# A graph network on one core: eight groups of the first gather summed from raw rows fetched during the table stage

## The chip, the cores and the metric

The kernel runs on one core of a Trainium2 chip. The core has TensorE (PE), VectorE (DVE), ScalarE (ACT), GpSimd (POOL) and SyncE (SP), each with its own instruction queue worked off in order, and 16 DMA engines that all queues share. The metric is the device time of one execution in microseconds (us).

## The reference

12,500 nodes with 128 features, 212,500 edges sorted by destination, each with one of 8 types. Two residual layers, each on normalised and rectified rows:

```
h = relu(layernorm(x))
xW = einsum('nd,rde->nre', h, W_rel)                 # 8 products per node
agg = segment_sum(xW[src, edge_type], dst)           # layer 0: gather and sum
h0 = agg + h @ W_self + b_conv
h0 = h + gelu(layernorm(h0))
x = x + h0 + mlp(layernorm(h0))                      # 128 -> 512 -> 128
h = relu(layernorm(x))
xt = h @ W.T + bias                                  # layer 1: attention over the edges
alpha = softmax over edges of one dst of leaky_relu(a_src[src] + a_dst[dst])
x = x + segment_sum(xt[src] * alpha, dst)
```

Sums commute with the products of layer 0: for a destination, the sum over edges of `h[src] @ W_rel[type]` equals the sum over types r of `(sum of h[src] over its edges of type r) @ W_rel[r]`.

## The kernel before

**Table stage.** For each of 98 blocks of 128 nodes: rows of x are normalised (DVE statistics, ACT L609), transposed (PE L1417), multiplied by the eight matrices (PE L1423, L1424), evicted into one of two buffers (DVE L878, ACT L619) and stored by SP (L405) to `rel_table` in DRAM. POOL prepares the edge lists early and then waits for `tables_ready` (L499).

**First gather stage.** The edges lie in 104 groups of 2048, and `G` has four slots, one group each. For a group POOL issues 16 indirect DMAs (`gather`, L502), one for each chunk of 128 edges, each fetching 128 rows of 512 bytes from `rel_table`. A slot is gathered again when ACT has put its next indices in place (`idx_ready`) and PE has used its rows (`agg_done`). PE sums a group with 16 matmuls of a one-hot tile by the gathered rows (`add_edges`, L1465); DVE adds the sums to `agg` (L1008) and makes the one-hot tile of the group after the next (`pick_group`, 2048 columns, L994, its key in PSUM).

Beside it runs the dense work, in batches of four blocks ("quads"). Batch n goes with groups 4n+8 to 4n+11, two groups of batches behind the gathers. In program order on DVE: group step, own-node product added (L1105), first statistics; group step, affine (L1054, L1055); group step, second norm (L1065 to L1067 and statistics); group step, third norm (L1075 and statistics); result (L1087, L1088). PE: group sum, own-node product (L1531, L1536); two group sums; MLP (`forward`: L1489, L1494, L1500); group sum; projection (`project`: L1489, L1522). A group step on DVE waits for that group's sum on PE, ACT's norms wait for DVE's statistics, PE's transposes for ACT. The 23 batches are one loop on each engine, and POOL's gathers are a loop of four groups, with the first four groups written out ahead of it.

**Attention stage.** Another 104 groups are gathered from `xt_table`, with softmax over the edges; it is the same program in both kernels.

Of the kernel before, what the change touches and what calls it, by code (L numbers as in the profile page):

```python
# [27 lines left out]
FIRST_TURN = 2  # L28
XT = D + HEADS
# [14 lines left out]
LAST = E - (GROUPS - 1) * GROUP  # L44
EVEN = (GROUPS - 1) // 16 * 16
# [99 lines left out]
def build(nc, x, src, dst, typ, W_rel, W_self, b_conv, g1, b1n, g2, b2n, W1, b1, W2, b2,  # L145
# [4 lines left out]
    x_mid = dram("x_mid", (P, BLOCKS, D))  # L150

    ctx = ExitStack()
    with ctx:
# [23 lines left out]
        x_res = sb("x_res", [P, BLOCKS + SPARE, D])  # L177
# [16 lines left out]
        here = sb("here", [1, 1], i32)  # L194

# [54 lines left out]
        typ_flat = g_flat[0:GROUPS, 2 * R * D + 4 * D:2 * R * D + 4 * D + GROUP]  # L250
# [11 lines left out]
        xw = g_flat[:, 0:2 * R * D].rearrange("p (s n) -> p s n", s=2)  # L262
        hs = g_flat[:, 2 * R * D:2 * R * D + 2 * D].rearrange("p (s n) -> p s n", s=2)
        hT = g_flat[:, 2 * R * D + 2 * D:2 * R * D + 4 * D].rearrange("p (s n) -> p s n", s=2)
# [34 lines left out]
        rest_key = banks[7][:, 3 * D + 2 * CHUNKS:3 * D + 3 * CHUNKS]  # L299
        picks = [onehot[:, :, :], m_flat[:, 0:CHUNKS * P].rearrange("p (a b) -> p a b", b=P)]  # L300
# [9 lines left out]
        s_store = [sem("s_store0"), sem("s_store1")]  # L310
# [5 lines left out]
        oh_ready, agg_done, c_group = (sem(n) for n in ("oh_ready", "agg_done", "c_group"))  # L316
        again_free, again_idx, again_gathered = sem("again_free"), sem("again_idx"), sem("again_gathered")
# [16 lines left out]
        fin_done, s_out, c_fin = sem("fin_done"), sem("s_out"), sem("c_fin")  # L334

# [49 lines left out]
        def _(sp):  # L385
# [4 lines left out]
            sp.dma_start(rows[:, 0, :], b_conv.rearrange("(o d) -> o d", o=1).to_broadcast([P, D])).then_inc(s_rows, 16)  # L390
            sp.wait_ge(s_edges_set, 3)
# [6 lines left out]
            for k in range(2):  # L398
                sp.sem_inc(s_store[k], 16)
            with sp.Fori(0, BLOCKS // 2) as i:  # L400
                for s in range(2):
                    b = i * 2 + s
                    sp.wait_ge(xwA_sb, b + 3)
                    sp.wait_ge(xwB_sb, b + 3)
                    sp.dma_start(rel_table.rearrange("(n r) e -> n (r e)", r=R)[bass.ds(b * P, P), :],  # L405
                                 xw[:, s, :]).then_inc(s_store[s], 16)
            for s in range(2):
                sp.wait_ge(s_store[s], 16 * (BLOCKS // 2) + 16)
# [3 lines left out]
            def store_quad(n, lo):  # L412

                sp.wait_ge(mid_ready, n + 1)
                sp.dma_start(x_mid[:, bass.ds(lo, QUAD), :], X[:, :, :]).then_inc(s_mid, 16)
                sp.wait_ge(xt_sb, n + 1)
                sp.dma_start(xt_table.rearrange("(b p) k -> p b k", p=P)[:, bass.ds(lo, QUAD), :], xt_sbuf[:, :, :]).then_inc(s_xt, 16)

            store_quad(0, first_of(0))
            sp.wait_ge(s_mid, 16)  # L420
            sp.wait_ge(s_xt, 16)
            with sp.Fori(1, AHEAD) as n:
                store_quad(n, first_of(n))
# [35 lines left out]
        def _(pool):  # L459
# [44 lines left out]

            pool.wait_ge(tables_ready[0], 1)
# [10 lines left out]
            with pool.Fori(0, (MAIN - SLOTS) // SLOTS) as i:  # L516
                for s in range(SLOTS):
                    first_gather(i * SLOTS + s + SLOTS, s)
            for gr in range((MAIN // SLOTS) * SLOTS, MAIN):
                first_gather(gr, gr % SLOTS)  # L520
# [41 lines left out]
        def _(act):  # L562
# [49 lines left out]
            def evict_high(b, j, pair):  # L612

                s = j % 2
                act.wait_ge(hT_ps, b + 1)
                norm(b + 2, s)
                act.wait_ge(xwB_ps, b + 1)
                act.wait_ge(s_store[s], pair * 16 + 16)
                a.copy(xw[:, s, 512:R * D], banks[2 + 3 * s][:, :]).then_inc(xwB_sb, 1)  # L619
# [6 lines left out]
            for i in range(ROUNDS):  # L626
                for j in range(WIDE):
                    if j == WIDE - 2 and i + 1 < ROUNDS:
                        act.wait_ge(h_norm, i + 2)
                    evict_high(i * WIDE + j, j, i * (WIDE // 2) + j // 2)  # L630
# [40 lines left out]
            def forward(n):  # L671
# [4 lines left out]
                for c in range(H // P):  # L676
                    act.wait_ge(up_ps, n * (H // P) + c + 1)
                    a.activation(hid[:, c % 2, :], banks[1 + c % 2][:, :], ACT.Gelu, bias=b1col[:, c:c + 1]).then_inc(up_sb, 1)
# [8 lines left out]
            idx_of = lambda n, s: next_indices(0, n * SLOTS + LAG * SLOTS + s, s, n * (16 * CHUNKS) + 16 * CHUNKS * (LAG + 1))  # L687
# [8 lines left out]

            def repeat_indices(repeated):
# [7 lines left out]
            def quad_scalar(n, lo, last, own):  # L705
# [9 lines left out]
                first_norm(n, lo)  # L715
                if not last:
                    idx_of(n, 1)
                first_gelu(n)
                if not last:
                    idx_of(n, 2)  # L720
                forward(n)
# [3 lines left out]
                if not last:  # L725
                    idx_of(n, 3)
                third_norm(n)

            quad_scalar(0, 0, False, True)
            with act.Fori(1, AHEAD - 1) as n:  # L730
                quad_scalar(n, first_of(n), False, True)
# [55 lines left out]
        def _(dve):  # L787
# [87 lines left out]
            def evict_low(b, s, pair):  # L875
                dve.wait_ge(xw_ps, b + 1)
                dve.wait_ge(s_store[s], pair * 16 + 16)
                v.tensor_copy(xw[:, s, 0:512], banks[1 + 3 * s][:, :]).then_inc(xwA_sb, 1)  # L878

            def low_round(i, j, turns, more, last):  # L880
# [4 lines left out]
                evict_low(i * WIDE + j, j % 2, i * (WIDE // 2) + j // 2)  # L885
# [193 lines left out]
            def quad_out(n, lo):  # L1079
# [4 lines left out]
                for h in range(2):  # L1084
                    both = banks[4 - h][:, 0:2 * (XT + HEADS)].rearrange("p (j k) -> p j k", k=XT + HEADS)
# [7 lines left out]
            def group_step(g, k, more):  # L1093
# [3 lines left out]
                if more:  # L1097
                    pick_group(c, g + 2, k)

# [7 lines left out]

            dve.wait_ge(agg_set, ROUNDS)
            with dve.Fori(0, LAG) as i:
                for s in range(SLOTS):  # L1110
                    group_step(i * SLOTS + s, s % 2, True)
# [43 lines left out]
            def quad_vector(n):  # L1155

                g = n * SLOTS + LAG * SLOTS
                last = isinstance(n, int) and n == AHEAD - 1
# [4 lines left out]
                quad_first(n, first_of(n))  # L1163
                group_step(g + 1, 1, not last)
                quad_affine(n)
# [4 lines left out]
                else:  # L1170
                    group_step(g + 3, 1, True)
                quad_third(n)
# [4 lines left out]
            quad_vector(0)  # L1177
            with dve.Fori(1, AHEAD - 1) as n:
                quad_vector(n)
            quad_vector(AHEAD - 1)  # L1180
# [222 lines left out]
        def _(pe):  # L1403
# [88 lines left out]
            def up(c):  # L1492

                t.matmul(banks[1 + c % 2][:, :], w1[:, c * P:(c + 1) * P], tT, start=True, stop=True).then_inc(up_ps, 1)  # L1494
# [22 lines left out]
            def project(n):  # L1517
# [3 lines left out]
                for j in range(QUAD):  # L1521
                    ins = t.matmul(banks[4 - j // 2][:, (j % 2) * (XT + HEADS):(j % 2 + 1) * (XT + HEADS)], tT[:, j * P:(j + 1) * P], wx[:, :],  # L1522
# [3 lines left out]
            def self_tensor(m, count):  # L1526

                pe.wait_ge(self_rows, m * QUAD + count)
                pe_stop(pe)
# [17 lines left out]

            def quad_tensor(n):

                landed = lambda s: (gathered[0][s], n * (16 * CHUNKS) + 16 * CHUNKS * (LAG + 1))  # L1550
# [115 lines left out]
```

## Time and profile before

| | us |
|---|---|
| median of 3 runs | 4537.03 (4535.65 to 4538.61) |
| profiled execution | 4538.96 |
| its span | 4537.2 |
| table stage, to POOL's first gather | 238.5 |
| attention stage, from about | 2408 |
| busy: PE / DVE / ACT / POOL | 2522.5 / 2525.4 / 603.7 / 3203.0 |

In a timeline a row has its start, its length, engine, line, operation, output and inputs, and in brackets the idle time ahead of it and what ended that. DVE's and PE's rows of a batch are to be read together: a bracket on DVE that names a PE line is a wait for a group's sum.

### The profile page before, as it was taken

The numbers are of one execution on the slowest core, as the hardware profiler recorded it, in microseconds if no ns is written. First come the engines' busy times: TensorE is split into PE (matmuls) and PEld (weight loads), VectorE is DVE, ScalarE is ACT, GpSimd is POOL, SyncE is SP. The second block draws the span as 40 slices with busy tenths as digits, with TensorE's granted clock in tenths as the row PEclk, the third lists the DMA queues.
The fourth block names the chain that finished last, engine by engine and source line by source line (L and its number), as shares of the span: only waits on it lengthen the run. The fifth ranks groups of instructions, "written<-read, shape, count | busy, mean of one in ns | idle before, by whom it ended". The sixth has DMA issues, their size and how long they took to land.

```text
span 4537.2 us, 52809 instructions
## 1 busy us (share of the span) xinstructions
PE 2522.5 (56%) x13901; PEld 2115.9 (47%) x13902; DVE 2525.4 (56%) x6772; ACT 603.7 (13%) x1536; POOL 3203.0 (71%) x3372
## 2 busy tenths in 40 slices
PE   7933354444444444344434676666666666666665
PEld 2423344343433434343433565555555555555655
DVE  5651333333333333333334777777777777777777
ACT  4500111111111111111121000000000000000000
POOL 1067777777777777777755777777777777777774
PEclk9966666766766666666666877877877777777777
DMA  7722222222222222222213222222222222222221
GB/s 255 268 66 53 58 60 59 57 62 57 61 57 59 60 57 62 57 60 59 57 49 103 55 56 59 56 57 59 57 59 56 57 59 57 59 57 57 59 57 43
DMA packets 170459, 312.57 MB, mean 69 GB/s; under 512 B 58980, under 2 KB 100108, under 8 KB 169615
## 3 DMA queue, kind: packets, MB, share of 16 engines
q0 software_dynamic: 107008, 222.77, 20.4%
q1 hardware_dynamic: 47810, 81.58, 5.0%
q10 hardware_dynamic: 15490, 6.87, 0.6%
q14 instruction: 138, 1.13, 0.1%
q8 instruction: 13, 0.21, 0.0%
HBM read 239.51 MB, written 71.49 MB: 69 GB/s over the span
## 4 chain that ended last, share of the span: by engine, by line
POOL 68%; issue 23%; DMA 3%; DVE 2%; PE 2%; ACT 1%; POOLq 0%; DVEq 0%; SPq 0%; ACTq 0%
POOL G L502 68%; DMA rel_table<-G 2%; DVE G L878 0%; PE bank L1423 0%; PE bank L1424 0%; PE quad L1423 0%; PE quad L1494 0%; PE quad L1424 0%; DMA G<-xt_table,idx 0%; PE bank L1465 0%; PE quad L1500 0%; ACT agg L634 0%; DMA x_res<-in_x 0%; ACT A L652 0%; DVE stats L793 0%
## 5 line engine op out<-in xcount | busy, mean ns | idle before, releaser
L502 POOL DMA_INDIRECT G<-rel_table,idx x1680 | 1602.5, 954 | 724.7 <-issue 511.2
L502 POOL DMA_INDIRECT G<-xt_table,idx x1664 | 1579.7, 949 | 545.6 <-issue 544.7
L1008 DVE SCALAR_TENSOR_TENSOR agg<-bank,sel,agg 128x128 f32 x208 | 64.0, 348 | 1072.2 <-PE bank L1465 1070.6
L1585 PEld LDWEIGHTS quad<-ident,top 128*128 128x128 f32 x3328 | 557.3, 262 | 132.3 <-issue 127.9
L1585 PE MATMUL quad<-ident,top 128*128 128x128 f32 x3328 | 558.9, 347 | 69.7 <-DVEq L1221 69.3
L1613 PE MATMUL bank<-M,onehot 128*128 128x132 f32 x3328 | 463.6, 297 | 182.8 <-DVE M L1270 182.8
L1613 PEld LDWEIGHTS bank<-M,onehot 128*128 128x128 f32 x3328 | 429.4, 206 | 214.6 <-issue 214.6
L1465 PE MATMUL bank<-G,onehot 128*128 128x128 f32 x1664 | 277.2, 344 | 389.8 <-DMA G<-rel_table,idx 385.5
L1465 PEld LDWEIGHTS bank<-G,onehot 128*128 128x128 f32 x1664 | 273.3, 261 | 394.5 <-issue 394.5
L1601 PE MATMUL bank<-Z,w_all 128*128 128x8 f32 x832 | 172.1, 335 | 475.9 <-issue 470.0
L1601 PEld LDWEIGHTS bank<-Z,w_all 128*128 128x128 f32 x832 | 165.3, 295 | 493.1 <-issue 493.1
L1489 PE MATMUL quad<-ident,A 128*128 128x128 f32 x200 | 54.3, 427 | 565.4 <-ACT A L652 565.4
L1465 PE MATMUL bank<-G,M 128*128 128x128 f32 x1664 | 262.8, 333 | 126.6 <-DMA G<-rel_table,idx 124.7
L1465 PEld LDWEIGHTS bank<-G,M 128*128 128x128 f32 x1664 | 256.2, 247 | 133.1 <-issue 133.1
L1489 PEld LDWEIGHTS quad<-ident,A 128*128 128x128 f32 x200 | 35.7, 216 | 573.6 <-issue 573.6
L1270 DVE TENSOR_TENSOR M<-G,bank 128x256 f32<-128x256 f32 (+2 forms) x312 | 252.7, 861 | 18.4 <-DVE onehot L1264 18.4
L1234 DVE TENSOR_REDUCE tops<-quad 128x4 f32<-128x2048 f32 x104 | 238.3, 2292 | 30.0 <-DVE Z L1231 19.6
L1264 DVE TENSOR_TENSOR onehot<-iota,bank 128x2048 f32<-128x2048 f32 x104 | 237.9, 2287 | 5.3
L1580 PE MATMUL quad<-ident,w_all 128*128 128x512 bf16 x416 | 187.8, 604 | 16.9 <-DVEq L1210 16.9
L746 ACT ACTIVATE fade<-fade_arg 128x8 f32<-128x8 f32 x104 | 21.7, 209 | 1138.1 <-DVEq L1245 1138.1
L1494 PE MATMUL quad<-Y,w 128*128 128x512 f32 x200 | 146.3, 849 | 16.9 <-ACT Y L669 16.9
L1500 PEld LDWEIGHTS quad<-w,w_all 128*128 128x128 f32 x800 | 119.9, 218 | 52.9 <-issue 33.3
(319 smaller groups left out, 3323.6 us busy)
## 6 DMA issues: line engine op xcount, KB each, us to landing
rel_table<-G SPq DMA_DIRECT2D x98, 512.0 KB, 2.7
G<-rel_table,idx POOLq DMA_INDIRECT x1680, 2.5
G<-xt_table,idx POOLq DMA_INDIRECT x1664, 7.2
xt_table<-w_all SPq DMA_DIRECT2D x25, 264.0 KB, 3.3
x_mid<-X SPq DMA_DIRECT2D x25, 256.0 KB, 2.0
out<-A SPq DMA_DIRECT2D x24, 256.0 KB
x_res<-in_x ACTq DMA_DIRECT2D x12, 448.0 KB, 4.8
x_res<-x_mid SPq DMA_DIRECT2D x3, 1792.0 KB, 15.0
```

The lines of the kernel that those rows point to most:

```text
L502: g.indirect_dma_start(out=G[:, s, c, 0:width], out_offset=None, in_=table, in_offset=bass.IndirectOffsetOnAxis(ap=idx[:, s, c:c + 1], axi ...
L1234: c.step(v.tensor_reduce(tops[:, :], quad[:, :].rearrange("p (j h e) -> p h j e", j=RUNS, h=HEADS), AX.XY, ALU.max))
L1264: v.tensor_tensor(onehot[:, :, :], iota1[:, :].rearrange("p (o e) -> p o e", o=1).to_broadcast([P, CHUNKS, P]), pick_key[:, k, :].rearrang ...
L1270: v.tensor_tensor(M[:, lo:hi, :, 0:HC], G[:, s, lo:hi, 0:D].rearrange("p c (h k) -> p c h k", h=HEADS), banks[7][:, lo * HEADS:hi * HEADS] ...
L1465: ins = t.matmul(banks[5 + k][:, 0:D], picks[k][:, c, :], G[:, s, c, 0:D], start=(c == 0), stop=(c == CHUNKS - 1))
L1489: ins = t.transpose(banks[0][:, j * P:(j + 1) * P], A[:, j, :], ident[:, :])
L1494: t.matmul(banks[1 + c % 2][:, :], w1[:, c * P:(c + 1) * P], tT, start=True, stop=True).then_inc(up_ps, 1)
L1500: ins = t.matmul(banks[3][:, j * D:(j + 1) * D], hid[:, c % 2, j * P:(j + 1) * P], w2[:, c, :], start=(c == 0 and j == 0), stop=(c == H // ...
L1580: t.matmul(banks[j][:, :], miss[:, k, j, :], ident4[:, :, :].rearrange("p h e -> p (h e)"), start=True, stop=False)
L1585: ins = t.matmul(banks[j][:, hd * P:(hd + 1) * P], top[:, j, hd:hd + 1].to_broadcast([P, P]), ident[:, :], start=False, stop=(hd == HEADS ...
L1601: ins = t.matmul(banks[5][:, j * 2 * HEADS:(j + 1) * 2 * HEADS], hit[:, j, :], Z[:, 1:3, :].rearrange("p a h -> p (a h)"), start=True, sto ...
L1613: ins = t.matmul(banks[6][:, 0:XT], onehot[:, c, :], M[:, c, :, :].rearrange("p h k -> p (h k)"), start=(c == 0), stop=(c == CHUNKS - 1))
```

## The change

Eight groups (15, 23, ..., 71; `EARLY_GROUPS`) are left out of the first gather. Their raw rows of x are fetched by POOL in the table stage, four chunks at a time through five staging buffers, and POOL stores them to `early_rows` in DRAM. In the gather stage SP loads them back in four pieces of four chunks for each group. DVE computes a piece's statistics, ACT normalises it in place, DVE makes two one-hot tiles of 128x512 for each chunk (destination by type; four types each, two buffers), and PE multiplies the rows by them into two banks, over all 16 chunks. Then ACT copies the two banks out and PE multiplies them by the eight matrices, which SP has loaded into the group's unused slot. The first of two batches works off pieces 0 and 1, the second pieces 2 and 3 and the final products, in the place of the group's sum. Besides, the table stage has four store buffers (`STORES`) instead of two, the batch loops and POOL's gather loop are written out, and some banks are renamed, with a wait of the own-node product for the previous batch's result (`xt_sb`).

```
+EARLY = 8
+EARLY_STEP = 2 * SLOTS
+EARLY_FIRST = EARLY_STEP + SLOTS * LAG - 1
+EARLY_GROUPS = range(EARLY_FIRST, EARLY_FIRST + EARLY * EARLY_STEP, EARLY_STEP)
 ...
 # SP
+            def load_rows(m, piece):
+                k = m * PIECES + piece
+                if k > 1:
+                    sp.wait_ge(hot_used, (k - 1) * 2 * QUAD)
+                sp.dma_start(early_raw[:, k % 2, :, :], early_rows[m, :, piece * QUAD:(piece + 1) * QUAD, :]).then_inc(rows_ready[k % 2], 16)
 ...
 # POOL, ahead of tables_ready
+            def fetch_rows(i):
+                k = i % STAGES
+                if i >= STAGES:
+                    pool.wait_ge(stage_out[k], i // STAGES * 16)
+                for c in range(QUAD):
+                    g.indirect_dma_start(out=stage[k][:, c, :], out_offset=None, in_=x, ...).then_inc(stage_in[k], 16)
+            def keep_rows(i):
+                k = i % STAGES
+                pool.wait_ge(stage_in[k], (i // STAGES + 1) * 16 * QUAD)
+                g.dma_start(early_rows[i // 4, :, i % 4 * QUAD:i % 4 * QUAD + QUAD, :], stage[k]).then_inc(stage_out[k], 16)
+            for i in range(EARLY * 4):
+                fetch_rows(i)
+                if i:
+                    keep_rows(i - 1)
+            keep_rows(EARLY * 4 - 1)
             pool.wait_ge(tables_ready[0], 1)
 ...
-                gather(rel_table, s, D, gathered[0][s])
+                if gr not in EARLY_GROUPS:
+                    gather(rel_table, s, D, gathered[0][s])
 ...
 # DVE
+            def early_hots(m, piece):
+                for i in range(2 * QUAD * piece, 2 * QUAD * (piece + 1)):
+                    h = i % 2
+                    if i > 1:
+                        dve.wait_ge(hot_used, m * 2 * CHUNKS + i - 1)
+                    v.tensor_tensor(hots[h], iota1[:, :].rearrange("p (o e) -> p o e", o=1).to_broadcast([P, 4, P]),
+                                    early_key[:, i // 2, 4 * h:4 * h + 4].rearrange("p (r o) -> p r o", o=1).to_broadcast([P, 4, P]), ALU.is_equal).then_inc(hot_ready, 1)
 ...
                 quad_first(n, first_of(n))
+                if m is not None and n % 2 == 0:
+                    early_keys(m)
+                    early_rows_stats(m, 0)
+                if m is not None and n % 2:
+                    early_hots(m, 2)
+                    early_rows_stats(m, 3)
                 group_step(g + 1, 1, not last)
+                if m is not None:
+                    early_hots(m, n % 2 * 3)
+                if m is not None and n % 2 == 0:
+                    early_rows_stats(m, 1)
                 quad_affine(n)
                 group_step(g + 2, 0, not last)
                 quad_second(n, first_of(n))
 ...
                     group_step(g + 3, 1, True)
+                if m is not None and n % 2 == 0:
+                    early_hots(m, 1)
+                    early_rows_stats(m, 2)
                 quad_third(n)
 ...
 # PE
+            def early_products(m, piece):
+                k = m * PIECES + piece
+                for c in range(QUAD * piece, QUAD * (piece + 1)):
+                    pe.wait_ge(early_ready, m * CHUNKS + c + 1)
+                    for h in range(2):
+                        pe.wait_ge(hot_ready, m * 2 * CHUNKS + 2 * c + h + 1)
+                        ins = t.matmul(banks[2 + 2 * h][:, :], early_raw[:, k % 2, c % QUAD, :], hots[h].rearrange("p r d -> p (r d)"), start=(c == 0), stop=(c == CHUNKS - 1))
+                        ins.then_inc(hot_used, 1)
+            def early_sums(m, k):
+                pe.wait_ge(oh_ready, EARLY_GROUPS[m] + 1)
+                pe.wait_ge(early_sb, m * 2 + 2)
+                pe.wait_ge(w_back, m * 16 + 16)
+                for q in range(R):
+                    ins = t.matmul(banks[5 + k][:, 0:D], early_sum[:, q * D:(q + 1) * D], w_rel[:, q * D:(q + 1) * D], start=(q == 0), stop=(q == R - 1))
+                ins.then_inc(agg_done, 1)
 ...
                 self_tensor(n, QUAD)
 ...
+                if m is not None and n % 2:
+                    early_products(m, 2)
                 for s in range(1, SLOTS - 1):
                     add_edges(g + s, s, s % 2, landed(s))
+                    if m is not None and s == 1:
+                        early_products(m, n % 2 * 3)
                 forward(n)
 ...
+                elif m is not None and n % 2:
+                    early_sums(m, 1)
                 else:
                     add_edges(g + SLOTS - 1, SLOTS - 1, 1, landed(SLOTS - 1))
+                if m is not None and n % 2 == 0:
+                    early_products(m, 1)
                 project(n)
```

(`stats_steps`, four BN_STATS, four BN_AGGR and fourteen short steps, is the helper that a piece's statistics share with the batch's own.)

DVE, in the second batch of a pair, from the second group's sum to the affine step (`iota` is the table 1 to 128, `rows` and `agg` on the left hold the two one-hot buffers). Before:

```order
L1008 SCALAR_TENSOR_TENSOR agg<-bank,sel,agg 128x128
L999 CAST bank<-nkey_all 128x16 [waits c_group]
L994 TENSOR_TENSOR M<-iota,bank 128x2048 [waits c_group]
L1054 TENSOR_TENSOR A<-A,bank 128x512 [waits norm1_done]
L1055 TENSOR_TENSOR A<-A,bank 128x512 [waits c_dense]
```

Of the change:

```order
L1131 SCALAR_TENSOR_TENSOR agg<-bank,sel,agg 128x128
L1249 TENSOR_TENSOR agg<-iota,agg 128x512 [waits c_group,hot_used]
L1249 TENSOR_TENSOR rows<-iota,agg 128x512 [waits hot_used]
L1249 TENSOR_TENSOR agg<-iota,agg 128x512 [waits hot_used]
L1249 TENSOR_TENSOR rows<-iota,agg 128x512 [waits hot_used]
L1249 TENSOR_TENSOR agg<-iota,agg 128x512 [waits hot_used]
L1249 TENSOR_TENSOR rows<-iota,agg 128x512 [waits hot_used]
L1249 TENSOR_TENSOR agg<-iota,agg 128x512 [waits hot_used]
L1249 TENSOR_TENSOR rows<-iota,agg 128x512 [waits hot_used]
L1177 TENSOR_TENSOR A<-A,bank 128x512 [waits norm1_done]
L1178 TENSOR_TENSOR A<-A,bank 128x512 [waits c_dense]
```

Eight one-hot tiles, each waiting for an earlier product on PE, have moved between the group's sum and the affine step, and the pick of an early group has gone.

PE, in the second batch of a pair, from the second group's sum to the third's (`early_raw` holds the normalised rows). Before:

```order
L1465 MATMUL bank<-G,M 128x128 [waits oh_ready]
L1465 MATMUL bank<-G,M 128x128 x15
L1462 REGISTER_ALU [waits gathered0_2]
L1465 MATMUL bank<-G,onehot 128x128 [waits oh_ready]
L1465 MATMUL bank<-G,onehot 128x128 x15
```

Of the change:

```order
L1630 MATMUL bank<-G,M 128x128 x15
L1722 MATMUL quad<-agg,early_raw 128x512 [waits hot_ready,early_ready]
L1722 MATMUL bank<-rows,early_raw 128x512 [waits hot_ready]
L1722 MATMUL quad<-agg,early_raw 128x512 [waits hot_ready,early_ready]
L1722 MATMUL bank<-rows,early_raw 128x512 [waits hot_ready]
L1722 MATMUL quad<-agg,early_raw 128x512 [waits hot_ready,early_ready]
L1722 MATMUL bank<-rows,early_raw 128x512 [waits hot_ready]
L1722 MATMUL quad<-agg,early_raw 128x512 [waits hot_ready,early_ready]
L1722 MATMUL bank<-rows,early_raw 128x512 [waits hot_ready]
L1630 MATMUL bank<-G,onehot 128x128 [waits gathered0_2,oh_ready]
```

Eight products that wait for DVE's tiles stand in PE's queue ahead of the third group's sum.

POOL, in the table stage, from the last of its preparations (`in_x` is x in DRAM; A, Y and X serve as staging buffers). Before:

```order
L494 MEMSET am 128x99x4 [waits s_pool]
L495 AFFINE_SELECT ident<-ident 128x512
L497 AFFINE_SELECT later<-later 128x128
L502 DMA G<-rel_table,idx 128x128 [waits tables_ready0,idx_ready0]
L502 DMA G<-rel_table,idx 128x128 x15
```

Of the change:

```order
L574 AFFINE_SELECT ident<-ident 128x512
L576 AFFINE_SELECT later<-later 128x128
L592 DMA early_raw<-in_x,early_idx 128x128 [waits early_set]
L592 DMA early_raw<-in_x,early_idx 128x128 x7
L599 DMA early_rows<-early_raw 128x512 [waits stage_in0]
L592 DMA A<-in_x,early_idx 128x128 x4
L599 DMA early_rows<-early_raw 128x512 [waits stage_in1]
L592 DMA Y<-in_x,early_idx 128x128 x4
L599 DMA early_rows<-A 128x512 [waits stage_in2]
```

128 fetches and 32 stores now stand in POOL's queue ahead of the first gather from the tables.

## Rows read from the trace of the kernel before

**Rows 1.** The page, part 4: the chain that ended last, by engine.

```profile
POOL 68%; issue 23%; DMA 3%; DVE 2%; PE 2%; ACT 1%; POOLq 0%; DVEq 0%; SPq 0%; ACTq 0%
```

**Rows 2.** Stages: length, PE, PEld, DVE, ACT, POOL busy, PE clock, DMA share, GB/s.

```profile
0.00:238.50 238.50, 193.87 (x522) 83.43 (x523) 150.84 (x554) 109.27 (x211) 20.86 (x28) 0.99 0.73 260
...
479.50:2242.70 1763.20, 803.63 (x4312) 692.66 (x4312) 629.71 (x2047) 303.34 (x704) 1334.50 (x1408) 0.68 0.22 59
```

**Rows 3.** Timeline of POOL: start, length, line, operation, idle before.

```profile
41.58 0.29 POOL L497 TENSOR_SCALAR_AFFINE_SELECT later<-later 128x128 f32<-128x128 f32 x1
238.55 1.17 POOL L502 DMA_INDIRECT G<-rel_table,idx  x1 [196.68 <-SPq L409]
...
479.53 1.25 POOL L502 DMA_INDIRECT G<-rel_table,idx  x1 [0.31 <-issue]
...
1039.44 1.25 POOL L502 DMA_INDIRECT G<-rel_table,idx  x1 [0.30 <-issue]
...
2242.68 1.26 POOL L502 DMA_INDIRECT G<-rel_table,idx  x1 [0.30 <-issue]
```

**Rows 4.** Waits of PE from 480 to 2240 us: total, times, longest.

```profile
PE bank L1465 <- DMA G<-rel_table,idx: 368.8, 44, 14.4
```

**Rows 5.** Timeline of DVE, one batch of the first gather stage.

```profile
1000.41 0.61 DVE L1008 SCALAR_TENSOR_TENSOR agg<-bank,sel,agg 128x128 f32 x2 [3.05 <-PE bank L1465]
...
1001.39 2.29 DVE L994 TENSOR_TENSOR onehot<-iota,bank 128x2048 f32<-128x2048 f32 x1
...
1007.41 0.68 DVE L135 BATCH_NORM_STATS2 stats<-agg 128x6 f32 x3 [0.25 <-DVE agg L1105]
...
1011.54 0.16 DVE L142 SCALAR_TENSOR_TENSOR shift<-mv,rstd 128x4 f32<-128x4 f32 x1
1015.81 0.62 DVE L1008 SCALAR_TENSOR_TENSOR agg<-bank,sel,agg 128x128 f32 x2 [4.11 <-PE bank L1465]
...
1019.72 0.69 DVE L1055 TENSOR_TENSOR A<-A,bank 128x512 f32<-128x512 f32 x1
1036.01 0.61 DVE L1008 SCALAR_TENSOR_TENSOR agg<-bank,sel,agg 128x128 f32 x2 [15.61 <-PE bank L1465]
...
1039.19 0.68 DVE L1065 TENSOR_TENSOR Y<-Y,A 128x512 f32<-128x512 f32 x1
1040.00 0.69 DVE L1066 TENSOR_TENSOR X<-x_res,Y 128x512 f32<-128x512 f32 x1
...
1082.10 0.61 DVE L1008 SCALAR_TENSOR_TENSOR agg<-bank,sel,agg 128x128 f32 x2 [3.27 <-PE bank L1465]
```

**Rows 6.** Timeline of PE in the same batch.

```profile
1009.72 5.82 PE L1465 MATMUL bank<-G,M 128*128 128x128 f32 x32 [3.50 <-DMA G<-rel_table,idx]
1029.71 6.05 PE L1465 MATMUL bank<-G,onehot 128*128 128x128 f32 x32 [14.17 <-DMA G<-rel_table,idx]
...
1049.46 3.78 PE L1494 MATMUL quad<-Y,w 128*128 128x512 f32 x4 [0.67 <-ACT Y L669]
...
1054.74 1.10 PE L1494 MATMUL quad<-Y,w 128*128 128x512 f32 x2
...
1059.37 3.74 PE L1465 MATMUL bank<-G,M 128*128 128x128 f32 x32
```

**Rows 7.** Timeline of PE in the table stage, one block's two products.

```profile
200.38 1.02 PE L1423 MATMUL quad<-w_all,G 128*128 128x512 f32 x2
201.24 1.02 PE L1424 MATMUL quad<-w_all,G 128*128 128x512 f32 x2
```

**Rows 8.** The page, part 6: issues of the gathers, median us to landing.

```profile
G<-rel_table,idx POOLq DMA_INDIRECT x1680, 2.5
```

**Rows 9.** Timeline of SP's queue, a direct transfer's issue.

```profile
0.79 0.45 SPq L380 DMA_DIRECT2D x_res<-in_x  x1
```

**Rows 10.** DMA queues: whole span (page, part 3), then the table stage alone.

```profile
q0 software_dynamic: 107008, 222.77, 20.4%
...
q1 hardware_dynamic: 16736, 55.05, 61.7%
```

More of the change, by code:

```diff
@@ L28 @@
 FIRST_TURN = 2
+STORES = 4
+STORE_W = STORES * R * D
 XT = D + HEADS
@@ L334, in build, with early_of, landed_of @@
         fin_done, s_out, c_fin = sem("fin_done"), sem("s_out"), sem("c_fin")
+        def early_of(n):
+            return n // 2 if n // 2 < EARLY else None
+        def landed_of(gr):
+            return 16 * CHUNKS * len([k for k in range(gr % SLOTS, gr + 1, SLOTS) if k not in EARLY_GROUPS])
         def turns_of(b):
@@ L396, in _ @@
                 sp.dma_start(tile[GROUPS - 1:GROUPS, 0:LAST], arr[full:E].rearrange("(g e) -> g e", g=1)).then_inc(s_edges, 16)
-            for k in range(2):
+            for k in range(STORES):
                 sp.sem_inc(s_store[k], 16)
[L400 to L406, printed above, removed]
@@ new lines, in load_weights, with store_quad_early @@
+            def load_weights(m):
+                sp.wait_ge(agg_done, EARLY_GROUPS[m] - SLOTS + 1)
+                sp.dma_start(w_rel.rearrange("p (r e) -> p r e", r=R), W_rel.rearrange("r d e -> d r e")).then_inc(w_back, 16)
+            def store_quad_early(n, m):
+                if n % 2 == 0:
+                    for piece in range(3):
+                        load_rows(m, piece)
+                store_mid(n, first_of(n))
+                if n % 2 == 0:
+                    load_rows(m, 3)
+                store_xt(n, first_of(n))
+                if n % 2 == 0:
+                    load_weights(m)
@@ L424, in _ @@
+            for k in range(STAGES):
+                sp.wait_ge(stage_out[k], 16 * len(range(k, EARLY * 4, STAGES)))
+            for n in range(AHEAD):
+                if n // 2 < EARLY:
+                    store_quad_early(n, n // 2)
+                else:
+                    store_quad(n, first_of(n))
+                if n == 0:
+                    sp.wait_ge(s_mid, 16)
+                    sp.wait_ge(s_xt, 16)
             sp.wait_ge(s_mid, 16 * AHEAD)
@@ L1171, in quad_vector @@
                     group_step(g + 3, 1, True)
+                if m is not None and n % 2 == 0:
+                    early_hots(m, 1)
+                    early_rows_stats(m, 2)
                 quad_third(n)
@@ L1175, in quad_vector @@
                 quad_out(n, first_of(n))
-            quad_vector(0)
-            with dve.Fori(1, AHEAD - 1) as n:
+            for n in range(AHEAD):
                 quad_vector(n)
-            quad_vector(AHEAD - 1)
             n = load_redo_count(dve)
@@ L1561, in quad_tensor @@
                     add_listed()
+                elif m is not None and n % 2:
+                    early_sums(m, 1)
                 else:
                     add_edges(g + SLOTS - 1, SLOTS - 1, 1, landed(SLOTS - 1))
+                if m is not None and n % 2 == 0:
+                    early_products(m, 1)
                 project(n)
-            with pe.Fori(0, AHEAD - 1) as n:
+            for n in range(AHEAD):
                 quad_tensor(n)
-            quad_tensor(AHEAD - 1)
             n = load_redo_count(pe)
```

153 lines of the change are left out of this document (111 added, 42 removed).

## The prediction

> **What bounds the kernel now.** I read the page's chain first, then the stages, then the timelines of one dense batch. By the chain POOL's gathers are the path: 68% of it is POOL, whose work there is the gather line L502, and another 23% is time in which an engine waits for nothing that the profile shows [rows 1]. A table by stage places that: a table stage up to 238.5 us, in which POOL is busy for 20.86 us only, and a first gather stage, in whose steady part POOL starts 1408 gathers in 1763.2 us, 1.252 us each [rows 2]. POOL's own timeline shows no gap but 0.3 us of issue between gathers [rows 3]. A group is 16 gathers, 20.04 us; a dense batch consumes four groups, so it comes round every 80.15 us, and two batches every 160.3.
>
> But what else would pace this stage? In the steady part PE waits for a landed gather twice in each batch, 368.8 us in 44 waits [rows 4], or 16.8 us per batch. PE, ACT and DVE work in order through one chain (group sums, own-node product, three norms, MLP, projection, then the next batch), so with gathers that never are late a batch takes 80.15 - 16.8 = 63.4 us. The one batch that I use below agrees: 81.7 us from one first group sum to the next [rows 5], with waits of 3.50 and 14.17 us in it [rows 6], leaves 64.0. The room beside the gathers is therefore 16.8 us a batch, 33.6 us a pair, and not the half of PE and DVE that their busy shares suggest.
>
> **The change part by part.** Of every two batches one group (of eight) is no longer gathered in this stage: 16 x 1.252 = 20.0 us of POOL, 160 us for all eight. If POOL kept the pace, a pair would take 140.3 us. The chain has then 140.3 - 2 x 63.4 = 13.5 us per pair for what is added to it. What is added, in DVE's order:
>
> *One piece's statistics*: the same steps as the batch's own, from 1007.41 to 1011.54 + 0.16, 4.3 us [rows 5]. Four a group.
> *One piece's eight one-hot tiles with eight products.* A tile is a DVE operation of 128x512, 0.69 us [rows 5]; a product is a 128x512 f32 matmul of two records. At the lower clock two of them took 3.78 us; later in the same batch one took 1.10 [rows 6], and in the table stage, at a granted clock of 0.99, they start 0.86 us apart [rows 2, 7]. The tiles have two buffers, so the eighth waits for the sixth product. PE has been idle ahead of most pieces, as it was ahead of the 3.78 row, so I take two products at 1.89 and four at 1.0: 0.8 + 3.8 + 4.0 + 0.7 = 9.3 us of DVE; all fast it is 0.8 + 6 x 0.86 + 0.7 = 6.7, all slow 12.8.
>
> In the first batch of a pair, with times after 1000 in the rows and no late gather, DVE would come to its second group step at 15.81 - 3.50 = 12.3 and to the third at 36.01 - 3.50 - 14.17 = 18.3. Now keys (two operations of 128 columns, 0.31 each by L1008, 0.6) and statistics stand between 11.7 and the second step: 16.6, and its 3.2 us end at 19.8. Then a piece and statistics, 13.6, stand ahead of the affine step's 1.4: 34.8, which is when the third step begins. That is 16.5 late. Another 13.6 stand between the fourth group step and the third norm, where PE has nothing else to give the chain. Sum 30.1.
>
> In the second batch a piece (to 21.0) and statistics (to 25.3) stand ahead of the second step. PE's products end 1.1 after the tiles and the group's own matmuls come behind them in its queue, 4.0 us at the higher clock (3.74 in [rows 6]): 26.1, step at 26.4. It is 2.2 shorter, as no pick is made for an early group: 27.4. The next piece ends at 36.7, its products at 37.8, the third group's at 41.8, the step begins at 42.1 instead of 18.3, 23.8 late. The early sum is 8 matmuls in place of 16, 1.9 back. Sum 21.9.
>
> A pair then takes 2 x 63.4 + 52.0 = 178.8 us, 18.5 more than now; eight pairs, 148 us. POOL is late nowhere in them: its seven groups need 140.
>
> *The lead.* While the chain is the bound, POOL has all four slots full when a batch begins. Now the second group of a batch lands 9.3 us after the first group sum (1009.72 against 1000.41 [rows 5, 6]); two more groups, 40.1, less the 2.5 us that a gather takes to land [rows 8], and POOL begins with the next batch 46.9 us after that sum. In the changed kernel it begins at that sum. After the eighth pair the chain runs at 63.4 instead of 80.15 for three batches until that is used: -47 us. It cannot be more, since it is bounded by the four slots.
>
> *The table stage.* POOL is free from 41.9 us, less a little for the two added loads ahead of the edge lists, and waits for the tables until 238.55 [rows 3]. 128 gathers at 1.252 are 160 us. The 32 stores by POOL are not in the trace of before: by the nearest rows between 0.45 us (a direct transfer's issue on SP) and 1.25 (a gather's slot), 14 to 40 us [rows 9]. POOL is through between 216 and 245. The 16 DMA engines are busy for 0.73 of 238.5 us, 174 [rows 2]. To it come the gathers, 20.4% x 16 engines x 4537 us / 3344 = 4.43 engine-us each, so 35 us, and 8.4 MB of stores at the rate of the q1 row (55.05 MB in 61.7% of 238.5), 22 us [rows 10]. 231 us of work at the 0.9 that busy slices reach is 257. Against it, four store buffers instead of two take away part of the waits for stores. Bounds -20 and +60, I take +20, nearest to the DMA sum.
>
> The loops that are written out cost nothing by my count: POOL's first four groups are written out already and run at the same slot. The new wait of the own-node product for the batch before has passed when its rows are ready.
>
> Sum, from the profiled execution (4538.96 us, span 4537.2; the median of the runs is 4537.03, so nothing lies between them): 4539 + 148 - 47 + 20 = 4660 us.
>
> **Rivals.**
> 1. *The work hides and POOL keeps the pace* (faster). For it: PE is busy for 46% and DVE for 36% of the steady part [rows 2], and 20 us a pair is what they would gain. Against it: the room is 13.5 us and 52 come. Its price: 4539 - 160 + 20 = 4399. One-hot tiles with both inputs in SBUF would add to it: in each batch one gather that begins under L1065 or L1066 (1039.19, both inputs in SBUF) takes 1.25 instead of 0.94 and ends with them, 22 further times from 479.53 to 2242.68 [rows 3, 5], while the 2.29 us pick with its key in PSUM delays none. 32 tiles of 0.69 us cover 18 gathers of a group, 18 x 0.31 = 5.7 us, 46 in all: 4445.
> The Trainium skill (SBUF - State Buffer, "Who interferes with whom") says that a tensor_tensor did not stall DMA, inferring that it takes only the shared pair's read side while descriptors are written; by it the rival would stay at 4399, and the row at 1039.44 speaks against it for a gather, which reads its indices.
> 2. *The chain bounds, but with cheap pieces.* All pieces at 6.7: 10.4 less per pair, 168.4, and 4539 + 65 - 47 + 20 = 4577. Break-even is a pair of 163.7 us; that needs the group products at the higher clock throughout and the statistics hidden behind PE as well. At 160 a pair: 4510.
> 3. *PE stays at the lower clock*: pieces of 12.8, 14 more per pair, 4772. For it: the granted clock of 0.68 in this stage. Against it: it rises within each MLP, and PE gets more to do.
> 4. *The table stage fills the DMA engines* and ends 60 us later: 4700.
>
> **How the numbers follow.** My forecast 0.64, rival 1 0.04, rival 2 0.13 above break-even (slower) and 0.09 below it (faster), which the keys and short waits that I rounded make possible, rival 3 and 4 together 0.10. A change within 0.2% (9 us) can't be told from none: 0.03 of rival 2 falls there, and the rest counts as slower: faster 0.12, same 0.03, slower 0.85. The range reaches from 4555 (just under all pieces fast) to 4770 (rival 3).
>
> **What would show it.** In the profile after, POOL should wait for group sums in each pair of the first 16 batches, DVE's waits for PE ahead of a group's sum should shrink, and PE should no longer wait for gathers there, with pairs some 179 us apart; behind them three batches near 63 us, then 80. The table stage should end near 258 with the DMA share above 0.85. Pairs of 140 us with POOL never waiting would prove me wrong; pairs of 179 with a time below 4540 would say that the lead or the table stage was misjudged.

## The result, and the profile after

The changed kernel takes 4600.69 us (median of 4 runs, 4598.05 to 4601.45), the kernel before 4536.34 (4535.41 to 4538.61) beside it: 1.0141 times, 95% interval 1.0125 to 1.0157. It is slower, as forecast, by 64 us instead of 121. The profiled execution took 4601.45 us, its span 4599.7.

I read the page first, the chain that ended last by engine:

```profile
POOL 40%; issue 14%; DVE 3%; PE 2%; DMA 1%; ACT 1%; POOLq 0%; DVEq 0%; ACTq 0%; SPq 0%
```

POOL's share of the chain was 68% [rows 1]. The shares now add up to 61%: the chain's list starts at about 1772 us, at one of the last early tiles and its product, and it says nothing on what came before, where most of the change lies. That is read from stages: the table stage, the steady pairs, and the batches behind the sixteenth. The columns are those of [rows 2].

```profile
0.00:233.00 233.00, 193.08 (x522) 86.22 (x523) 154.70 (x555) 108.36 (x209) 160.93 (x189) 0.97 0.95 339
437.00:1700.00 1263.00, 704.26 (x3160) 466.87 (x3160) 660.78 (x2233) 253.59 (x598) 833.21 (x851) 0.77 0.22 60
1834.00:2353.00 519.00, 241.61 (x1370) 206.81 (x1369) 200.10 (x651) 96.74 (x225) 392.78 (x415) 0.69 0.23 60
```

The table stage fills the DMA engines (0.95 instead of 0.73 busy). In the steady pairs the engines that compute are busier, at a granted clock of 0.77 instead of 0.68 [rows 2]; POOL does fewer gathers in longer time. Who waits there for whom changed sides. First two of POOL's waits between 437 and 1834 us, then two of PE's (total, times, longest):

```profile
POOL G L581 <- PE bank L1630: 176.4, 9, 27.1
POOL G L581 <- ACT idx L743: 32.4, 22, 4.3
...
PE quad L1722 <- DVE agg L1249: 184.0, 32, 11.9
...
PE bank L1630 <- DMA G<-rel_table,idx: 11.2, 1, 11.2
```

PE's waits for gathers, two in every batch before [rows 4], are down to one in all, and POOL waits for group sums instead. To place the 64 us I followed one marker through both traces: DVE's own-node add, which comes once in a batch. Start, length, engine, line. The kernel before, batches 0, 16 and 23:

```profile
438.52 0.68 DVE L1105 TENSOR_TENSOR agg<-agg,quad 128x512 f32<-128x512 f32 x1
...
1729.87 0.69 DVE L1105 TENSOR_TENSOR agg<-agg,quad 128x512 f32 x1 [2.77 <-PE quad L1536]
...
2288.87 0.69 DVE L1105 TENSOR_TENSOR agg<-agg,quad 128x512 f32<-128x512 f32 x1 [0.27 <-PE quad L1536]
```

The changed kernel, the same three:

```profile
432.47 0.68 DVE L1257 TENSOR_TENSOR agg<-agg,quad 128x512 f32<-128x512 f32 x1
...
1834.05 0.69 DVE L1257 TENSOR_TENSOR agg<-agg,quad 128x512 f32<-128x512 f32 x1 [0.43 <-PE quad L1703]
...
2353.60 0.69 DVE L1257 TENSOR_TENSOR agg<-agg,quad 128x512 f32<-128x512 f32 x1 [0.58 <-PE quad L1703]
```

- before the pairs: 432.47 - 438.52 = -6.0 us (forecast +20);
- eight pairs: 1401.6 against 1291.3, +110.2 (forecast +148);
- the seven batches behind them: 519.6 against 559.0, -39.5 (forecast -47).

The sum is +64.7; the spans differ by 62.5. The pairs and the lead came out smaller than forecast, the table stage with the other sign; the sequence is the one that was forecast. One pair in DVE's timeline of the changed kernel, first batch (steps of group sums are L1131, one-hot tiles L1249):

```profile
1134.08 0.61 DVE L1131 SCALAR_TENSOR_TENSOR agg<-bank,sel,agg 128x128 f32 x2 [4.09 <-PE bank L1630]
...
1144.41 0.68 DVE L143 BATCH_NORM_STATS2 agg<-early_raw 128x6 f32<-128x128 f32 x3 [0.17 <-DVE agg L1232]
...
1149.67 0.61 DVE L1131 SCALAR_TENSOR_TENSOR agg<-bank,sel,agg 128x128 f32 x2 [0.98 <-DVE early_shift L150]
...
1152.73 0.68 DVE L1249 TENSOR_TENSOR agg<-iota,agg 128x512 f32<-128x512 f32 x1
...
1155.64 0.69 DVE L1249 TENSOR_TENSOR agg<-iota,agg 128x512 f32<-128x512 f32 x1 [1.63 <-PE quad L1722]
...
1161.88 0.69 DVE L1249 TENSOR_TENSOR rows<-iota,agg 128x512 f32<-128x512 f32 x1 [0.16 <-PE bank L1722]
1162.49 0.67 DVE L143 BATCH_NORM_STATS2 agg<-early_raw 128x6 f32<-128x128 f32 x3
...
1168.47 0.61 DVE L1131 SCALAR_TENSOR_TENSOR agg<-bank,sel,agg 128x128 f32 x2 [0.18 <-issue]
...
1226.82 0.61 DVE L1131 SCALAR_TENSOR_TENSOR agg<-bank,sel,agg 128x128 f32 x2 [3.58 <-PE bank L1630]
...
1250.95 0.61 DVE L1131 SCALAR_TENSOR_TENSOR agg<-bank,sel,agg 128x128 f32 x2 [1.34 <-PE bank L1630]
...
1264.34 0.61 DVE L1131 SCALAR_TENSOR_TENSOR agg<-bank,sel,agg 128x128 f32 x2 [3.76 <-PE bank L1630]
...
1308.38 0.61 DVE L1131 SCALAR_TENSOR_TENSOR agg<-bank,sel,agg 128x128 f32 x2 [3.89 <-PE bank L1630]
```

The first batch takes 1226.82 - 1134.08 = 92.7 us (forecast 93.5), the second 81.6 (85.3). The third step comes 34.4 us behind the first in the first batch (34.8), 37.5 in the second (42.1).

### The profile page after: what moved, and what is told of

Read it like the earlier page. It is cut to its first block, busy times and chain, and to the rows that moved or that the text cites. A ratio compares the mean times of both kernels' runs of the same rounds, so it can differ in the third digit from the quotient of the medians.

```text
span 4599.7 us, 51772 instructions
## 1 busy us (share of the span) xinstructions
PE 2713.3 (59%) x14285; PEld 2114.1 (46%) x14286; DVE 2796.4 (61%) x7733; ACT 660.1 (14%) x1678; POOL 3252.2 (71%) x3404
## 4 chain that ended last, share of the span: by engine, by line
POOL 40%; issue 14%; DVE 3%; PE 2%; DMA 1%; ACT 1%; POOLq 0%; DVEq 0%; ACTq 0%; SPq 0%
POOL G L581 40%; DMA G<-xt_table,idx 1%; PE bank L1630 0%; PE quad L1659 0%; DVE w L1418 0%; PE quad L1665 0%; ACT A L753 0%; DVE edge L1421 0%; DVE w L1383 0%; PE quad L1654 0%; PE quad L1687 0%; DVE top L1385 0%; DVE stats L143 0%; DVE var L129 0%; DVE rstd L131 0%
## 5 line engine op out<-in xcount | busy, mean ns | idle before, releaser
L581 POOL DMA_INDIRECT G<-rel_table,idx x1552 | 1512.5, 975 | 693.2 <-issue 462.8
L1131 DVE SCALAR_TENSOR_TENSOR agg<-bank,sel,agg 128x128 f32 x208 | 63.7, 346 | 773.2 <-PE bank L1630 636.6
L1630 PE MATMUL bank<-G,onehot 128*128 128x128 f32 x1664 | 242.6, 315 | 144.8 <-DMA G<-rel_table,idx 140.4
L1630 PEld LDWEIGHTS bank<-G,onehot 128*128 128x128 f32 x1664 | 241.3, 233 | 154.2 <-issue 154.1
L1722 PE MATMUL quad<-agg,early_raw 128*128 128x512 f32 x256 | 170.0, 752 | 184.8 <-DVE agg L1249 184.0
L1630 PE MATMUL bank<-G,M 128*128 128x128 f32 x1408 | 188.4, 299 | 81.5 <-DMA G<-rel_table,idx 79.7
L1630 PEld LDWEIGHTS bank<-G,M 128*128 128x128 f32 x1408 | 184.4, 215 | 87.6 <-issue 87.6
L1722 PEld LDWEIGHTS quad<-agg,early_raw 128*128 128x128 f32 x256 | 49.1, 225 | 271.0 <-issue 258.0
```

The costliest lines, as they stand in the source:

```text
L581: g.indirect_dma_start(out=G[:, s, c, 0:width], out_offset=None, in_=table, in_offset=bass.IndirectOffsetOnAxis(ap=idx[:, s, c:c + 1], axi ...
L1131: c.beside(v.scalar_tensor_tensor(row, banks[5 + k][:, 0:D], sel[:, w, bass.ds(g, 1)], row, ALU.mult, ALU.add))
L1630: ins = t.matmul(banks[5 + k][:, 0:D], picks[k][:, c, :], G[:, s, c, 0:D], start=(c == 0), stop=(c == CHUNKS - 1))
L1722: ins = t.matmul(banks[2 + 2 * h][:, :], early_raw[:, k % 2, c % QUAD, :], hots[h].rearrange("p r d -> p (r d)"), start=(c == 0), stop=(c ...
```

## The experiments

All kernels ran beside the kernel before: 4534.82 us for e1 to e4, 4535.71 for e5 to e7. My theory was that the added work lengthens the chain of a batch past POOL's pace. The rivals: (A) the written-out loops or the renamed banks cost the time; (B) the one-hot tiles, with both inputs in SBUF, slow POOL's gathers, and POOL still paces; (C) the time is lost by the fetch and its transfers, not by the later work.

**e1, nothing early.** Four store buffers and loops written out stay; no group is early.

```diff
-EARLY_GROUPS = range(EARLY_FIRST, EARLY_FIRST + EARLY * EARLY_STEP, EARLY_STEP)
+EARLY_GROUPS = ()
...
-            return n // 2 if n // 2 < EARLY else None
+            return None
```

> The change without its early groups: all 104 groups are gathered, no rows are fetched, kept or worked off; four store buffers and written-out loops stay. Chain theory (the added DVE and PE steps lengthen the batch): batches are 80.15 us as before, the table stage ends at 206 to 233 us with nothing added to its DMA, so 4505 to 4532 us. Rival A (the loss comes from the written-out loops or renamed banks): slower than 4537, up to 4600.

4527.83 us, ratio 0.9983 (0.9973 to 0.9992). Rival A falls: batches are 80 us apart as before. POOL's first gather from the tables, here, comes 23 us before that of [rows 3]:

```profile
215.50 1.17 POOL L579 DMA_INDIRECT G<-rel_table,idx  x1 [172.72 <-SPq L451]
```

Four buffers alone are worth 23 us to the table stage. Of these only 7 reach the end: the last gather for attention starts 22 us earlier (4470.99 against 4493.33), but the span then lasts 55.4 us more instead of 43.9. e2 and e5 have 57.2 and 43.3 us there, so it isn't the buffers as such. The page's chain of e1, by engine:

```profile
POOL 41%; DVE 28%; issue 22%; PE 5%; DVEq 3%; DMA 1%; ACT 0%; POOLq 0%; ACTq 0%; SPq 0%
```

DVE has 28% of it in e1 and 30% in e2, and 2% to 6% in every other run: in these two the attention stage ends by DVE's work, which runs behind the gathers. Why it does so there is open.

**e2, groups skipped.** The eight groups are fetched and kept, and nothing is done with them; their share of the sums is missing from the output.

```diff
-                if m is not None:
-                    early_hots(m, n % 2 * 3)
-                if m is not None and n % 2 == 0:
-                    early_rows_stats(m, 1)
```

(and likewise the loads, the other pieces, statistics, relu and products)

> The change with the early groups skipped by POOL and fetched in the table stage, but without their later work: no loads, statistics, tiles or products, and the early group's sum is eight products of the matrices with themselves, so the output lacks these groups. Chain theory: POOL paces again, pairs 140 us, 4537 - 160 - 6 = 4371 us. Rival A (loops, banks): above 4400. Rival B (POOL is slowed by DVE operations with two SBUF inputs in the tiles): also 4371, since the tiles are gone; e3 tells B apart.

4381.34 us, ratio 0.9661 (0.9645 to 0.9677). Rival C falls, and A again: with fetch and stores, and without the later work, pairs take 140.0 us (batches 2 to 16: (1575.97 - 596.16) / 7), seven groups of POOL. The time is 10 us above what I wrote, with 13 us more behind the last gather than before. POOL paces again; DVE's own-node add of batches 2 and 16, and PE's waits for gathers (437 to 1700 us):

```profile
596.16 0.68 DVE L1244 TENSOR_TENSOR agg<-agg,quad 128x512 f32<-128x512 f32 x1
...
1575.97 0.69 DVE L1244 TENSOR_TENSOR agg<-agg,quad 128x512 f32<-128x512 f32 x1
...
PE bank L1604 <- DMA G<-rel_table,idx: 211.5, 28, 14.7
```

**e3, statistics behind the second norm.** They stand in the gap in which DVE waits for the MLP; pieces stand two in each batch as they did in the second one.

```diff
                 quad_second(n, first_of(n))
+                for m_of, piece in stats_of(n):
+                    if piece == 0:
+                        early_keys(m_of)
+                    early_rows_stats(m_of, piece)
```

> The change with the same work, but all four statistics of a group stand behind the second norm, where DVE waits 15 to 17 us for the MLP, and the first batch has its two pieces where the second has them. Chain theory: the second batch keeps 81 us (its group product on PE ends after the statistics anyway), the first becomes 81 + 1.8 (a whole group sum) + 2.2 (a pick) = 85 instead of 93: pair 166 instead of 174, 4600 - 64 = 4537 us. Rival B (POOL slowed by the tiles): 4600, since tiles and gathers are as many. Rival A: 4600.

4548.3 us, ratio 1.0027 (1.0017 to 1.0036). Pairs take 87.8 + 82.6 or 79.6 us, 167 to 171, some 5 us less than in the changed kernel. Statistics and pieces moved together, so how much of this the gap hides is not shown apart. Rival B falls: with as many tiles and gathers the time drops by 52 us, and POOL doesn't pace, as it still waits for sums, 126.7 us in six waits between 437 and 1834. The time is 11 us above what I wrote, since I had set the pair at 166.

**e4, two store buffers.** As the changed kernel, with `STORES = 2`.

> The change with two store buffers in the table stage as before. If the four buffers paid for the added DMA work: the first gather from the tables begins near 257 us instead of 233, 4625 us. If the DMA engines had room anyway: 233 to 238, 4600 to 4605.

4640.2 us, ratio 1.0231 (1.0214 to 1.0248). The first gather from the tables, and the table stage (columns of [rows 2]):

```profile
273.17 1.01 POOL L581 DMA_INDIRECT G<-rel_table,idx  x1 [46.68 <-SPq L451]
...
0.00:273.00 273.00, 205.31 (x522) 85.91 (x523) 152.99 (x554) 108.57 (x209) 160.51 (x188) 0.96 0.84 289
```

With e1 this makes four cases: the added fetch delays the tables by 273.17 - 238.55 = 34.6 us with two buffers and 233.00 - 215.50 = 17.5 with four; four buffers gain 23.1 without the fetch and 40.2 with it. The pairs are those of the changed kernel.

**e5, one piece in every batch.** Five groups, each spread over four batches; one piece where the second batch had its second one, statistics as in e3.

```diff
-EARLY = 8
-EARLY_STEP = 2 * SLOTS
+EARLY = 5
+EARLY_STEP = 4 * SLOTS
...
                 group_step(g + 1, 1, not last)
                 if m is not None:
-                    early_hots(m, n % 2 * 3)
...
+                    early_hots(m, n % 4)
```

> Five early groups instead of eight, each spread over four dense batches with one piece in every batch, in the place of the second batch's second piece; the statistics stand behind the second norm, where e3 had them. Chain theory: a batch without late gathers takes 63.4 us, a piece adds 8.5 to 10 (e3's pairs of 167 to 170 us held four), so 72 to 73.5 us, while POOL gathers fifteen groups in four batches, 300.6 us or 75.2 a batch: POOL paces, batches 0 to 20 come some 75 to 76 us apart instead of 80.7, PE still waits for gathers and POOL does not wait for sums. About 4538 - 100 + 10 for gathers that tiles delay, with the table stage as before or some us earlier: 4415 to 4450 us. Rival (any piece costs more than the room, since it always stands in the chain and the banks 2 and 4 or the loops add to it): batches stay above 80 us and the time at 4530 or more.

4445.42 us (4442.9 to 4449.09), ratio 0.9802 (0.9786 to 0.9818): faster than both kernels. From batch 4 to batch 20 a batch takes 76.0 us, near POOL's 75.2. POOL's gathers and PE's waits for them from 437 to 1700 us:

```profile
L581 POOL DMA_INDIRECT G<-rel_table,idx x996 | 960.9, 965 | 303.6 <-issue 302.0 <-ACT idx L743 0.9 <-PE bank L1622 0.6
...
PE bank L1622 <- DMA G<-rel_table,idx: 77.2, 18, 12.2
```

POOL waits for sums for 0.6 us in this stretch, and little room (77.2 us in 17 batches) is left beside its gathers. So the trade that lost with four pieces in two batches wins with four in four.

**e6, statistics only**, and **e7, pieces only**. e6 leaves out tiles, products and the early sums (the product with W_rel takes other data); e7 leaves out statistics and relu, so that products take the rows as fetched.

```diff
e6
-                if m is not None:
-                    early_hots(m, n % 2 * 3)
...
-                    if m is not None and s == 1:
-                        early_products(m, n % 2 * 3)
e7
-                if m is not None and n % 2 == 0:
-                    early_rows_stats(m, 1)
...
-                if m is not None:
-                    early_rows_scalar(m, n % 2 * 3)
```

> The changed kernel with loads, keys, statistics and relu of the early rows, without the one-hot tiles, their products and the copy of the sums (the product with W_rel takes other data in place of the sums). By the working of the prediction the statistics alone put off the chain by 11.5 us in the first batch of a pair and by about 0 in the second: 126.8 + 12 = 139 us a pair, at or just under POOL's 140.3. So pairs of 140 to 143 us and 4373 to 4400 us in all, near e2's 4381. Rival (statistics carry half of the added time, as their four places stand in the chain with the whole 4.4 us and the landing of their rows): 126.8 + 24 = 151 us a pair, some 4440 us.

> The changed kernel with loads, keys, one-hot tiles, products and sums, without statistics and relu (products take the raw rows as fetched). Measured pairs of 174.1 less some 12 us of statistics: 162 us, 4538 + 8 x 0.6 - 40 for the lead - 6 = 4507 us; by my own terms 166.8 a pair, 4546. Rival (statistics and ACT's relu carry half): pairs of 150 us and 4420 to 4450.

e6 takes 4368.04 us, ratio 0.963 (0.9614 to 0.9646), e7 4522.51, ratio 0.9971 (0.9961 to 0.9982). Their gathers from 437 to 1700 us, e6 and then e7, with DVE's own-node add of e7's batches 2 and 16:

```profile
L581 POOL DMA_INDIRECT G<-rel_table,idx x1008 | 956.7, 949 | 307.1 <-issue 306.2 <-ACT idx L743 0.6 <-PE bank L1624 0.3
```

```profile
L581 POOL DMA_INDIRECT G<-rel_table,idx x888 | 873.8, 984 | 389.9 <-issue 283.7 <-PE bank L1619 104.3 <-ACT idx L743 1.8
...
611.43 0.69 DVE L1251 TENSOR_TENSOR agg<-agg,quad 128x512 f32<-128x512 f32 x1 [0.83 <-PE quad L1692]
...
1757.33 0.69 DVE L1251 TENSOR_TENSOR agg<-agg,quad 128x512 f32<-128x512 f32 x1
```

With statistics alone POOL paces: pairs of 140.3 us and no time lost, so by themselves they are hidden. (e6 ends 13 us below e2, which does less: the pairs are alike, and e6 has 43.0 us behind its last gather where e2 has 57.2.) With pieces alone POOL waits for sums, 104.3 us there, and pairs take 163.7 us (batches 2 to 16: (1757.33 - 611.43) / 7), 23 above POOL's pace. Against the changed kernel's 174.1, statistics and ACT's normalising cost another 10.4 us a pair, once the pieces have used up the room. Both rivals on record fall: the statistics add nothing by themselves, where half of the added time was their price, and the pieces alone do not stay at 150 us a pair. e7's end came 15 us above what I wrote, 14 of it from pairs of 163.7 instead of 162.

## Why the prediction was right, and where its size was off

**The direction and the chain: right, the size not.** The sum was +121 us and the spans differ by 62.5: of the 58.5 us between them the pairs are 38 and the table stage 26, and the lead, smaller than forecast, takes 7.5 back. That the time lies nearest to rival 2's 4577 is chance, since its condition, all products fast, did not hold. POOL's gathers were the bound, POOL lost it to the chain of group sums, norms and MLP, and the gathers saved were worth nothing there. e2 and e7 show it from both sides: without the later work POOL paces at 140.0 us a pair, with tiles and products alone POOL waits for PE.

**The pair: 178.8 forecast, 174.1 measured; its base of 63.4 us a batch was too high.** Eight times 4.7 is the 38 us between +148 and +110. I took a batch of 80.15 us and subtracted the 16.8 that PE waits for gathers. What a batch takes with no late gather is seen in the changed kernel itself, behind the eighth pair. Two of its batches in DVE's timeline, first steps:

```profile
1830.48 0.61 DVE L1131 SCALAR_TENSOR_TENSOR agg<-bank,sel,agg 128x128 f32 x2 [4.03 <-PE bank L1630]
...
1891.14 0.61 DVE L1131 SCALAR_TENSOR_TENSOR agg<-bank,sel,agg 128x128 f32 x2 [4.73 <-PE bank L1630]
...
1950.60 0.61 DVE L1131 SCALAR_TENSOR_TENSOR agg<-bank,sel,agg 128x128 f32 x2 [3.43 <-PE bank L1630]
```

60.7 and 59.5 us, 60.1 on average. PE in the first of them:

```profile
1833.73 3.74 PE L1630 MATMUL bank<-G,M 128*128 128x128 f32 x32
1837.31 3.74 PE L1630 MATMUL bank<-G,onehot 128*128 128x128 f32 x32
```

These sums take 3.74 us each, right behind other work. The same two of a batch before took 5.82 and 6.05, behind waits of 3.50 and 14.17 [rows 6]. The granted clock of these stretches (eighth figure of a row, share of 2.4 GHz), the kernel before and then the changed one:

```profile
1009.70:1015.50 5.80, 5.78 (x32) 5.64 (x32) 1.68 (x10) 3.28 (x9) 4.50 (x5) 0.64 0.21 57
1029.70:1035.70 6.00, 5.99 (x32) 5.86 (x32) 0.00 (x0) 0.10 (x1) 4.48 (x5) 0.61 0.21 55
```

```profile
1833.70:1841.00 7.30, 7.30 (x66) 7.15 (x65) 5.19 (x26) 1.60 (x5) 5.47 (x7) 1.00 0.20 54
```

Behind a late gather a sum begins at the lower level and reaches the upper one near its end (the two stretches start at 0.50; their last 1.3 and 1.5 us have 1.00 and 0.93); in the batch without one both sums have the upper level throughout. In this batch a late gather thus costs its wait and some 2 us more of the sum behind it, and I subtracted only the wait. Two such sums are 4.4 us a batch; 3.3 of them show in the base. With 60.1 for the base, the added work of a pair is 174.1 - 120.2 = 53.9 us, against my 52.0: 32.6 in the first batch (30.1), 21.5 in the second (21.9). The pieces were of the size that I took: the four of this pair last 9.8, 8.9, 9.0 and 7.5 us on DVE (9.3 each). Their products in PE's timeline, first two of the three slow ones of the first batch, then the first and the last of the second batch's last piece, and the sum that they hold up:

```profile
1153.55 2.05 PE L1722 MATMUL quad<-agg,early_raw 128*128 128x512 f32 x2 [11.63 <-DVE agg L1249]
1155.39 1.91 PE L1722 MATMUL bank<-rows,early_raw 128*128 128x512 f32 x2
...
1252.64 1.10 PE L1722 MATMUL quad<-agg,early_raw 128*128 128x512 f32 x2 [2.23 <-DVE agg L1249]
...
1259.50 1.02 PE L1722 MATMUL bank<-rows,early_raw 128*128 128x512 f32 x2
1260.36 3.73 PE L1630 MATMUL bank<-G,onehot 128*128 128x128 f32 x32
```

In this pair the first products behind an idle stretch are slow, and all eight of a piece are fast where another piece and a sum went ahead. So rival 3 (all slow) and rival 2 (all fast, 168.4 a pair) both miss; three pieces of four were as I took them.

**The lead: -47 forecast, -39.5 measured.** The two batches of 60.2 and 61.0 and the third of 77.8 are there, with the first late gather in the third (1956.21). The term took POOL to be full at the last first sum. It was not quite: in a second batch of a pair it also waits 3.40 us for ACT's indices (at 1773.17) and gathers more slowly under the tiles, and by a count of slots from there it began the next batch about 4 us behind that sum. That part is argued from one stretch; the rest I have not placed.

**The table stage: +20 forecast, -6 measured.** The sum of DMA work was near: 231 us forecast, 0.95 x 233 = 221 here, 0.84 x 273 = 229 in e4. What failed is the share at which the engines do it, and that I let the gain from four buffers go at nothing inside the value. I allowed 0.9; four buffers reach 0.95, two 0.84. So the fetch costs 34.6 us with two buffers and 17.5 with four. My 18.5 (257 - 238.5) was worked out from a stage with two, and that it meets the 17.5 is luck. e1 and e4 show 23 us for the four buffers, 40 where the fetch competes. POOL's stores cost near the middle of my bounds, here one between two gathers:

```profile
51.41 0.95 POOL L592 DMA_INDIRECT early_raw<-in_x,early_idx  x1 [0.31 <-issue]
52.36 0.60 POOL L599 DMA_DIRECT2D early_rows<-early_raw  x1
53.27 0.98 POOL L592 DMA_INDIRECT A<-in_x,early_idx  x1 [0.30 <-issue]
...
233.00 1.01 POOL L581 DMA_INDIRECT G<-rel_table,idx  x1 [5.01 <-SPq L451]
```

It takes its 0.60 us of POOL and 0.3 of issue, and POOL was through with all of them 5 us before the tables were.

**Rival 1 and the loops.** POOL never kept the pace, since the room was 2 x (80.15 - 60.1), less the saved 20.0, that is 20.1 us a pair and not 13.5, still far from 54. Break-even was a pair of 163.7 by my lead and table stage; by the measured ones (39.5 and 6.0 us, both gains) it is 160.4 + 45.5 / 8 = 166. So e7, with pairs of 163.7, ends below the kernel before, at 0.9971. The loops cost nothing that e1 could show.

## What to carry to other kernels

When you take work off the engine that sets the pace, first read the room: what a round takes when nothing is late, best from a stretch where a lead is being used up, and not the round less its waits, since the work behind a wait may run slower too. Work moved to engines that are busy for less than half of the time still lengthens the round if they work through one chain in order; divide it into pieces that fit the room of every round (one in each, here) rather than filling some rounds past it. Where one change alters buffers and traffic together, price each alone.

## What the runs showed that I had not expected

Gathers slow down under DVE's one-hot tiles, some by more than the 0.31 us of [rows 3]. The changed kernel's POOL while tiles run (1152.73 to 1162.57), and after them:

```profile
1155.79 1.36 POOL L581 DMA_INDIRECT G<-rel_table,idx  x1 [0.30 <-issue]
1157.45 1.40 POOL L581 DMA_INDIRECT G<-rel_table,idx  x1 [0.30 <-issue]
...
1163.69 0.95 POOL L581 DMA_INDIRECT G<-rel_table,idx  x1 [0.30 <-issue]
```

Over 437 to 1700 us a gather takes 949 ns in e6, without tiles, and 984 in e7, with them. It is the tiles and not the products on PE: in that stretch of the changed kernel 164 gathers overlap a tile and take 1.11 us on average, 69 of them over 1.1, while the 34 that overlap only products of early rows take 0.95 and none is slower. That is 26 us in all; over the seven and a quarter pairs of the stretch I estimate 3.6 us a group, where rival 1 was priced with 5.7 (18 x 0.31 is 5.6).

The Trainium skill (SBUF — State Buffer, "Who interferes with whom") says that in a probe a tensor_tensor did not stall DMA, and also that a DVE instruction with two SBUF inputs contends with a GpSimd instruction that reads SBUF. The tiles have two SBUF inputs and a gather reads its indices, so these rows agree with the second statement, which the prediction left out. What the slower gathers cost is seen only where POOL paces: in e5, 965 ns and 76.0 us a batch against 75.2.

PE ran at a higher granted clock where it had the early products to do: 0.68 before, 0.71 in e2 and e6 without them, 0.77 in the changed kernel, 0.80 in e7, each from 437 to 1700 us. The group sum right behind the products takes 3.73 us (1260.36), where the one in its place took 6.05 behind a late gather [rows 6]. So part of the added work was paid for by shorter sums; how much in all no run shows apart.
